# The layout of the moving score operand in an attention and feed-forward layer: Q in runs of 32 bytes, K spaced as before

## The chip, the cores and the metric

The kernel runs on one core of a Trainium2 chip. The metric is the device time of one launch in microseconds (us); the median of three runs before the change is 1847.9 us (1847.12 to 1848.06).

## What is computed

The input is 8 x 1024 tokens of 512 channels. Attention here is within one token, between its 16 heads of 32 channels: for every token a 16 x 16 score matrix.

```python
def attn(x):                                   # x is the layer-normed input
    qkv = (x @ W_qkv + b_qkv).reshape(B, N, 3, 16, 32)
    q, k, v = qkv[:, :, 0] * 32 ** -0.5, softmax(qkv[:, :, 1], axis=-1), qkv[:, :, 2]
    a = einsum('bnhd,bngd->bnhg', q, k)
    return einsum('bnhg,bngd->bnhd', a, v).reshape(B, N, 512)

xn = layernorm(x)
out = x + attn(xn) + ternary_linear(gelu(ternary_linear(xn, w_up)), w_down)   # 512 -> 2048 -> 512
```

## The kernel before

Tokens go in 16 groups of 4 tiles of 128 tokens. Values enter TensorE as f16 pairs, a high and a low part. For each tile K and Q are transposed on TensorE by a permutation matrix (`turn_qk`), copied from PSUM to `rows` by ScalarE (`qk_out`), spread over partitions by DMA into `KT` and `QT` (`spread_k`, `spread_q`), and read back by `scores`: one 128 x 128 matmul for each octet of 8 tokens, with K stationary and Q moving, four of them to a piece. VectorE masks each piece (only the blocks of one token with itself count), ScalarE and GpSimd split it into high and low parts, and `weigh` multiplies it with V. In each group these pieces are put between the projections (`project`), the up matmuls (`up`) and the down matmuls (`down`) in a fixed order on TensorE, tile 0 and 1 of the attention running while tiles 2 and 3 are projected, the rest during `down`. `scores` of one piece waits for the mask of the piece before.

Of the kernel before, what the change touches and what calls it, by code (L numbers as in the profile page):

```python
# [23 lines left out]
ALU = mybir.AluOpType  # L24
# [3 lines left out]
F16 = mybir.dt.float16  # L28
U32 = mybir.dt.uint32

P = 128
# [28 lines left out]
def layer_kernel(nc, x, w_qkv, b_qkv, w_up, w_down, out):  # L60
# [10 lines left out]
    PAIRS = FC // 2  # L71
    PAIRED = HEADS // 2
    OCT = P // 8
    assert C == 512 and D == 32 and FC == 16 and CC == 4

    x_groups = x.rearrange("a b c -> (a b) c").rearrange("(s i p) c -> s p i c", i=TILES, p=P)
# [2 lines left out]
    with ExitStack() as ctx:  # L79
        def sb(name, shape, dt):  # L80
            return ctx.enter_context(nc.sbuf_tensor(name, shape, dt))
# [4 lines left out]
        def sem(name):  # L86
# [6 lines left out]
        bias = sb("bias", [P, 3, C], F32)  # L93
        ident = sb("ident", [P, P], F16)
        minus_ident = sb("minus_ident", [P, P], F16)
        order = sb("order", [P, P], F16)
        ident32 = sb("ident32", [P, P], F32)
        blocks = sb("blocks", [P, P], F32)
        parity = sb("parity", [P, 2], F32)
# [40 lines left out]
        KT, QT, V16, af, a_hi, a_lo = (work[n] for n in ("KT", "QT", "V16", "af", "a_hi", "a_lo"))  # L140
        kr, qr, vr, v1, o0, o1, o2, K16, Q16, rows = (
            work[n] for n in ("kr", "qr", "vr", "v1", "o0", "o1", "o2", "K16", "Q16", "rows"))
# [79 lines left out]
        def wait_if_any(engine, semaphore, value):  # L222

            if not isinstance(value, int) or value > 0:
                engine.wait_ge(semaphore, value)
# [4 lines left out]
        @block.sync  # L230
        def _(sp):
            sp.dma_start(x_next[:], x_groups[0]).then_inc(x_loaded, 16)
            sp.dma_start(bias_rows[:], b_qkv.rearrange("(p n) -> p n", p=P)).then_inc(bias_rows_in, 16)
            for c in range(CC):
                sp.dma_start(pre["wqkv"][:, c], w_qkv[c * P:(c + 1) * P, :]).then_inc(wqkv_in[c], 16)
            sp.dma_start(bias[:].rearrange("p a b -> p (a b)"),
                         b_qkv.rearrange("(a n) -> a n", a=1).partition_broadcast(P)).then_inc(bias_in, 16)
            for c in range(4):
                sp.dma_start(pre["wup"][:, 4 * c:4 * c + 4],
                             w_up.rearrange("(f p) c -> p f c", p=P)[:, 4 * c:4 * c + 4]).then_inc(wup_in[c], 16)  # L240
            for c in range(CC):
                sp.dma_start(pre["wdn"][:, c], w_down[c * P:(c + 1) * P, :]).then_inc(wdn_in[c], 16)

            def spread_k(s, i):

                sp.wait_ge(rows_out, 8 * s + 2 * i + 1)
                src = rows[:, 0].rearrange("p (x n) -> p x n", x=8)
                dst = KT[:, i % 2].rearrange("p (x a n) -> p a x n", x=8, a=2)
                for a in range(2):
                    for row in (0, 2 * D):  # L250
                        sp.dma_start(dst[row:row + 2 * D, a], src[2 * D * a:2 * D * (a + 1)]).then_inc(kT_in[i % 2], 16)

            def spread_q(s, i):

                sp.wait_ge(rows_out, 8 * s + 2 * i + 2)
                src = rows[:, 1].rearrange("p (x n) -> p x n", x=8)
                dst = QT[:, i % 2].rearrange("p (x a n) -> p a x n", x=8, a=2)
                for a in range(2):
                    at = 2 * D * a
                    sp.dma_start(dst[0:2 * D, a], src[at:at + 2 * D]).then_inc(qT_in[i % 2], 16)  # L260
                    sp.dma_start(dst[2 * D:3 * D, a], src[at + D:at + 2 * D]).then_inc(qT_in[i % 2], 16)
                    sp.dma_start(dst[3 * D:4 * D, a], src[at:at + D]).then_inc(qT_in[i % 2], 16)

            def group(s, more):
                spread_k(s, 0)
                spread_q(s, 0)
                if more:
                    sp.wait_ge(res_ready, 4 * s + 4)
                    sp.wait_ge(xf_ready, 4 * s + 4)
                    sp.dma_start(x_next[:], x_groups[s + 1]).then_inc(x_loaded, 16)  # L270
                for i in range(1, TILES):
                    spread_k(s, i)
                    spread_q(s, i)
                for i in range(TILES):
                    sp.wait_ge(final_ready, 4 * s + i + 1)
                    sp.dma_start(out_tiles[s, i], xres[:, i]).then_inc(stored, 16)

            group(0, True)
            with sp.Fori(1, GROUPS - 1) as s:
                group(s, True)  # L280
            group(GROUPS - 1, False)
            sp.wait_ge(stored, 64 * GROUPS)
# [3 lines left out]
        def _(pe):  # L286
# [62 lines left out]
            def turn_qk(s, i, j):  # L349

                n = 2 * i + j
                pe.wait_ge((klo_ready, qlo_ready)[j], 4 * s + i + 1)
                if n >= 2:
                    pe.wait_ge(rows_out, 8 * s + n - 1)
                for m in range(PAIRED):
                    src = (K16, Q16)[j][:, m].rearrange("p a n -> p (a n)")
                    last = pe.transpose(tp[j][:, m * P:(m + 1) * P], src, order[:])  # L357
                last.then_inc(qk_turned, 1)

            def scores(s, i, j):  # L360

                n = 4 * i + j
                if j == 0:
                    pe.wait_ge(kT_in[i % 2], 128 * s + 64 * (i // 2) + 64)
                    pe.wait_ge(qT_in[i % 2], 192 * s + 96 * (i // 2) + 96)
                wait_if_any(pe, af_ready, 16 * s + n)

                k_oct, q_oct = (t[:, i % 2].rearrange("p (i c l) -> p i l c", i=2, l=8)[:, j // 2] for t in (KT, QT))
                for m in range(4):
                    last = pe.matmul(sc[:, m], k_oct[:, 4 * (j % 2) + m], q_oct[:, 4 * (j % 2) + m], start=True, stop=True)  # L370
                last.then_inc(sc_done, 1)

            def weigh(s, i, j):
# [85 lines left out]
                        if more and (i, g) in turned:  # L459
                            turn_x(s + 1, turned[i, g])  # L460

            pe.wait_ge(consts_made, 7)
            for i in range(TILES):
                turn_x(0, i, first=True)
            pe.wait_ge(xT_ready, TILES)
# [16 lines left out]
        def _(dve):  # L482
            def own_token():

                dve.wait_ge(consts_made, 7)
                dve.tensor_reduce(parity[:], ident32[:].rearrange("p (a u) -> p u a", u=2), AX.X,
                                  ALU.add).then_inc(blocks_ready, 1)
                dve.wait_ge(blocks_ready, 1)
                b3 = blocks[:].rearrange("p (a u) -> p a u", u=2)
                dve.tensor_tensor(b3, b3, parity[:].unsqueeze(1).broadcast_to([P, P // 2, 2]),  # L490
                                  ALU.mult).then_inc(blocks_ready, 1)
                dve.wait_ge(blocks_ready, 2)
# [322 lines left out]
        def _(act):  # L815
# [49 lines left out]
            def qk_out(s, i, j):  # L865
                if j == 0:
                    wait_if_any(act, sc_done, 16 * s + 4 * max(i - 1, 0))
                act.wait_ge(qk_turned, 8 * s + 2 * i + j + 1)

                tiles = 2 * s + (i - 1) // 2 + 1  # L870
                wait_if_any(act, (kT_in, qT_in)[j][(i - 1) % 2], (64, 96)[j] * tiles)
                act.copy(rows[:, j].rearrange("p (x m t) -> p x m t", x=8, m=PAIRED),  # L872
                         tp[j][:].rearrange("p (m x t) -> p x m t", x=8, m=PAIRED)).then_inc(rows_out, 1)

            def gelu(s, f):
                p = f // 2
# [138 lines left out]
        def _(pool):  # L1015
            def prepare():
                pool.memset(ident32[:], 1.0).then_inc(consts_step, 1)
                pool.memset(ident[:], 1.0).then_inc(consts_step, 1)
                pool.memset(order[:], 1.0).then_inc(consts_step, 1)
                pool.memset(minus_ident[:], -1.0).then_inc(consts_step, 1)  # L1020
                pool.memset(blocks[:], 1.0 / K_SCALE).then_inc(consts_step, 1)
                pool.memset(half[:], 0.5).then_inc(consts_made, 1)
                pool.wait_ge(consts_step, 5)
                pool.affine_select(out=ident32[:], in_=ident32[:], compare_op=ALU.is_equal, fill=0.0, base=0,
                                   pattern=[[-1, P]], channel_multiplier=1).then_inc(consts_made, 1)
                pool.affine_select(out=ident[:], in_=ident[:], compare_op=ALU.is_equal, fill=0.0, base=0,
                                   pattern=[[-1, P]], channel_multiplier=1).then_inc(consts_made, 1)
                pool.affine_select(out=minus_ident[:], in_=minus_ident[:], compare_op=ALU.is_equal, fill=0.0, base=0,
                                   pattern=[[-1, P]], channel_multiplier=1).then_inc(consts_made, 1)
                for i in range(2):  # L1030
                    o3 = order[:, 64 * i:64 * i + 64].rearrange("p (q u l) -> p q u l", q=4, u=2)
                    pool.affine_select(out=o3, in_=o3, compare_op=ALU.is_equal, fill=0.0, base=-16 * i,
                                       pattern=[[-32, 4], [-1, 2], [-2, 8]],
                                       channel_multiplier=1).then_inc(consts_made, 1)
                b3 = blocks[:].rearrange("p (a b) -> p a b", b=32)

                pool.affine_select(out=b3, in_=b3, compare_op=ALU.is_ge, fill=0.0, base=0,
                                   pattern=[[-32, 4], [0, 32]], channel_multiplier=1).then_inc(consts_step, 1)
                pool.wait_ge(consts_step, 6)
                pool.affine_select(out=b3, in_=b3, compare_op=ALU.is_ge, fill=0.0, base=31,  # L1040
                                   pattern=[[32, 4], [0, 32]],
                                   channel_multiplier=-1).then_inc(consts_made, 1)
# [148 lines left out]
```

## Time and profile before

| what | value |
|---|---|
| median of three runs | 1847.9 us |
| span of the profiled execution | 1846.1 us |
| TensorE matmul (PE) busy | 1800.1 us, 98% |
| TensorE weight load (PEld) busy | 947.7 us, 51% |
| VectorE (DVE) busy | 1413.6 us, 77% |
| ScalarE (ACT) busy | 1088.4 us, 59% |
| GpSimd (POOL) busy | 997.5 us, 54% |
| chain that ended last: share of PE, and of its score matmuls (L370) | 94%, 13% |
| share of 16 DMA engines taken by packets | 22.9% |

The chain is followed back from the last instruction, at each step to what released it. Busy times of matmuls overlap in the pipeline, so one matmul's mean duration is longer than the pace at which they follow each other. The granted TensorE clock is full throughout.

### The profile page before, as it was taken

The numbers are of one execution on the slowest core, as the hardware profiler recorded it, in microseconds if no ns is written. First come the engines' busy times: TensorE is split into PE (matmuls) and PEld (weight loads), VectorE is DVE, ScalarE is ACT, GpSimd is POOL, SyncE is SP. The second block draws the span as 40 slices with busy tenths as digits, with TensorE's granted clock in tenths as the row PEclk, the third lists the DMA queues.
The fourth block names the chain that finished last, engine by engine and source line by source line (L and its number), as shares of the span: only waits on it lengthen the run. The fifth ranks groups of instructions, "written<-read, shape, count | busy, mean of one in ns | idle before, by whom it ended". The sixth has DMA issues, their size and how long they took to land.

```text
span 1846.1 us, 32768 instructions
## 1 busy us (share of the span) xinstructions
PE 1800.1 (98%) x11328; PEld 947.7 (51%) x11328; DVE 1413.6 (77%) x2018; ACT 1088.4 (59%) x1520; POOL 997.5 (54%) x868
## 2 busy tenths in 40 slices
PE   1999999999999999999999999999999999999999
PEld 0555454555545555454555545555454554545554
DVE  7787786868868687786868878687786868868675
ACT  4774656647465574755647465574655746566573
POOL 2165573745737365573645737456473654737455
PEclk9999999999999999999999999999999999999999
DMA  7021221303122131222203122131221313122021
GB/s 290 17 76 47 69 58 57 68 23 80 50 66 57 30 80 45 68 51 58 68 27 80 51 63 57 33 81 45 68 51 41 77 35 79 46 68 57 24 67 47
DMA packets 293630, 113.43 MB, mean 61 GB/s; under 512 B 274016, under 2 KB 274016, under 8 KB 293088
## 3 DMA queue, kind: packets, MB, share of 16 engines
q1 hardware_dynamic: 293600, 113.04, 22.9%
q8 instruction: 18, 0.29, 0.1%
q14 instruction: 12, 0.10, 0.0%
HBM read 29.10 MB, written 16.78 MB: 25 GB/s over the span
## 4 chain that ended last, share of the span: by engine, by line
PE 94%; DVE 3%; issue 2%; ACT 1%; DMA 0%; POOL 0%; DVEq 0%; ACTq 0%; POOLq 0%
PE proj L328 26%; PE ud L398 24%; PE ud L345 23%; PE sc L370 13%; PE ov L381 3%; PE tp L357 3%; PE tp L315 2%; DVE region L671 0%; PE ud L408 0%; DVE region L680 0%; PE tp L302 0%; DVE region L618 0%; DMA x_next<-in_L_attn_x_dram 0%; ACT region L879 0%; ACT wdT L843 0%
## 5 line engine op out<-in xcount | busy, mean ns | idle before, releaser
L328 PE MATMUL proj<-wq,xT 128*128 128x512 f16 x2304 | 531.7, 380 | 20.5 <-issue 20.5
L398 PE MATMUL ud<-wdT,region 128*128 128x512 f16 x2048 | 501.1, 380 | 0.0
L345 PE MATMUL ud<-xT,wuT 128*128 128x512 f16 x2048 | 480.0, 379 | 2.0 <-ACT region L879 2.0
L1089 POOL TENSOR_TENSOR region<-region 128x512 f16<-128x512 f32 x256 | 325.6, 1277 | 122.7 <-ACT region L916 122.1
L328 PEld LDWEIGHTS proj<-wq,xT 128*128 128x128 f16 x2304 | 225.8, 99 | 288.6 <-issue 23.5
L345 PEld LDWEIGHTS ud<-xT,wuT 128*128 128x128 f16 x2048 | 198.1, 99 | 219.2 <-ACT region L879 3.8
L916 ACT CAST region<-region 128x512 f16<-128x512 f32 x256 | 159.2, 622 | 248.2 <-DVE region L660 248.2
L398 PEld LDWEIGHTS ud<-wdT,region 128*128 128x128 f16 x2048 | 192.0, 100 | 186.0
L370 PE MATMUL sc<-region 128*128 128x128 f16 x1024 | 281.6, 410 | 2.3 <-DVE region L660 2.1
L1100 POOL TENSOR_TENSOR region<-region 128x512 f32<-128x512 f32 x112 | 143.0, 1276 | 234.5 <-DVE region L680 234.5
L671 DVE TENSOR_SCALAR region<-region 128x1024 f16<-128x1024 f32 x128 | 134.8, 1053 | 167.7 <-ACT region L879 167.7
L660 DVE TENSOR_TENSOR region<-sc,blocks 128x512 f32<-128x512 f32 x256 | 172.7, 674 | 62.7 <-PE sc L370 60.3
L673 DVE SCALAR_TENSOR_TENSOR region<-region 128x1024 f16<-128x1024 f32 x128 | 210.6, 1646 | 4.4
L1069 POOL TENSOR_TENSOR region<-region,kinv 128x512 f32<-128x512 f32 x64 | 67.1, 1049 | 257.4 <-DVE kinv L639 257.4
L370 PEld LDWEIGHTS sc<-region 128*128 128x128 f16 x1024 | 139.7, 148 | 88.8 <-DVE region L660 23.3
L879 ACT ACTIVATE region<-ud 128x512 f32<-128x512 f32 x256 | 153.0, 598 | 21.9 <-PE ud L345 19.1
L618 DVE SCALAR_TENSOR_TENSOR region<-proj,ln,bias 128x512 f32<-128x512 f32 x192 | 141.5, 737 | 31.3 <-PE proj L328 31.3
L872 ACT COPY region<-tp 128x1024 f16<-128x1024 f16 x128 | 128.7, 1005 | 36.3 <-PE tp L357 36.3
L885 ACT ACTIVATE region<-region 128x1024 f32<-128x1024 f32 x128 | 136.1, 1064 | 7.9
L381 PEld LDWEIGHTS ov<-region 128*128 128x128 f16 x2048 | 94.0, 98 | 56.7
L680 DVE TENSOR_TENSOR region<-region 128x512 f32<-128x512 f32 x128 | 118.0, 922 | 0.0
L894 ACT ACTIVATE region<-region 128x512 f32<-128x512 f32 x64 | 40.5, 633 | 129.4 <-DVE region L629 129.4
(127 smaller groups left out, 2114.1 us busy)
## 6 DMA issues: line engine op xcount, KB each, us to landing
region<-region SPq DMA_DIRECT2D x384, 128.0 KB, 2.9
x_next<-in_L_attn_x_dram SPq DMA_DIRECT2D x16, 1024.0 KB, 5.3
region<-region SPq DMA_DIRECT2D x256, 64.0 KB, 2.3
out_dram<-region SPq DMA_DIRECT2D x64, 256.0 KB, 2.0
region<-in_L_ffn_w_up_dram SPq DMA_DIRECT2D x4, 1024.0 KB, 15.4
region<-in_L_ffn_w_down_dram SPq DMA_DIRECT2D x4, 1024.0 KB, 15.0
region<-in_L_attn_W_qkv_dram SPq DMA_DIRECT2D x4, 768.0 KB, 8.4
bias<-in_L_attn_b_qkv_dram SPq DMA_DIRECT2D x1, 768.0 KB, 11.7
```

The source lines that it names most:

```text
L328: last = pe.matmul(proj[n % 2][:], xT[:, part, c, i * P:(i + 1) * P], wq16[:, wpart, c, col * C:(col + 1) * C], start=(k == 0), stop=(k == ...
L345: last = pe.matmul(ud[f % 2][:], wuT[:, c, f * P:(f + 1) * P], xT[:, part, c, :], start=(c == 0 and part == 0), stop=(c == CC - 1 and part ...
L370: last = pe.matmul(sc[:, m], k_oct[:, 4 * (j % 2) + m], q_oct[:, 4 * (j % 2) + m], start=True, stop=True)
L381: last = pe.matmul(ov[:, n % 8], a[:, n], V16[:, i, :, n * D:(n + 1) * D], start=(k == 0), stop=(k == 1))
L398: last = pe.matmul(ud[i % 2][:], hT[:, part, f, i * P:(i + 1) * P], wdT[:, f, :], start=(f == 0 and part == 0), stop=(f == FC - 1 and part ...
L618: dve.scalar_tensor_tensor(out=dst, in0=proj[n % 2][:], scalar=gain[:, i:i + 1], in1=bias[:, col], op0=ALU.mult, op1=ALU.add).then_inc(pro ...
L660: dve.tensor_tensor(af[:, j % 2].rearrange("p (m n) -> p m n", m=4), sc[:], blocks[:].unsqueeze(1).broadcast_to([P, 4, P]), ALU.mult).then ...
L673: dve.scalar_tensor_tensor(out=dst[1], in0=hp, scalar=H_SCALE, in1=dst[0], op0=ALU.mult, op1=ALU.subtract).then_inc(hlo_ready, 1)
L879: act.activation(hf[:, p % 2, (f % 2) * GT:(f % 2 + 1) * GT], ud[f % 2][:], ACT.Gelu, scale=1.0 / X_SCALE).then_inc(gelu_done, 1)
L916: act.copy(a_hi[:, 4 * j:4 * j + 4].rearrange("p a b -> p (a b)"), af[:, j % 2]).then_inc(ahi_ready, 1)
L1089: pool.tensor_tensor(a_lo[:, 4 * j:4 * j + 4].rearrange("p a b -> p (a b)"), af[:, j % 2], a_hi[:, 4 * j:4 * j + 4].rearrange("p a b -> p ...
L1100: pool.tensor_tensor(hacc, hpart[:, 0] if p == 1 else hacc, hpart[:, p % 2], ALU.add).then_inc(hacc_ready, 1)
```

## The change

Two permutation matrices take the place of one. That of K is the old one. That of Q sorts the tokens by octet, so that after the copy by ScalarE the 16 elements of a token pair and half sit together (32 bytes), and the pieces of one octet are next to each other. The copy of Q reads PSUM in runs of two elements instead of 16. The DMA of Q moves one contiguous piece of 1024 elements per partition instead of eight pieces of 128. The moving operand of `scores` is read as 4 x 2 runs of 16 f16, instead of 128 elements that stand 8 elements apart; the stationary operand is read as before. One more constant is made at the start.

```diff
             def spread_q(s, i):
-                src = rows[:, 1].rearrange("p (x n) -> p x n", x=8)
-                dst = QT[:, i % 2].rearrange("p (x a n) -> p a x n", x=8, a=2)
+                src = rows[:, 1]
+                dst = QT[:, i % 2].rearrange("p (a n) -> p a n", a=2)
...
-                    last = pe.transpose(tp[j][:, m * P:(m + 1) * P], src, order[:])
+                    last = pe.transpose(tp[j][:, m * P:(m + 1) * P], src, (k_order, q_order)[j][:])
...
-                k_oct, q_oct = (t[:, i % 2].rearrange("p (i c l) -> p i l c", i=2, l=8)[:, j // 2] for t in (KT, QT))
+                k_oct = KT[:, i % 2].rearrange("p (i c l) -> p i l c", i=K_SETS, l=K_LANES)
+                q_oct = QT[:, i % 2].rearrange("p (a n q g) -> p n q a g", a=2, n=OCT, q=4)
                 for m in range(4):
-                    last = pe.matmul(sc[:, m], k_oct[:, 4 * (j % 2) + m], q_oct[:, 4 * (j % 2) + m], start=True, stop=True)
+                    n = 4 * j + m
+                    last = pe.matmul(sc[:, m], k_oct[:, n // K_LANES, n % K_LANES], q_oct[:, n], start=True, stop=True)
...
-                act.copy(rows[:, j].rearrange("p (x m t) -> p x m t", x=8, m=PAIRED),
-                         tp[j][:].rearrange("p (m x t) -> p x m t", x=8, m=PAIRED)).then_inc(rows_out, 1)
+                if j == 0:
+                    act.copy(rows[:, 0].rearrange("p (x m t) -> p x m t", x=4 * K_SETS, m=PAIRED),
+                             tp[0][:].rearrange("p (m x t) -> p x m t", x=4 * K_SETS, m=PAIRED)).then_inc(rows_out, 1)
+                else:
+                    act.copy(rows[:, 1].rearrange("p (y m u) -> p y m u", y=P // 2, m=PAIRED),
+                             tp[1][:].rearrange("p (m y u) -> p y m u", y=P // 2, m=PAIRED)).then_inc(rows_out, 1)
...
+                o3 = q_order[:].rearrange("p (n q u) -> p n q u", n=OCT, q=4)
+                pool.affine_select(out=o3, in_=o3, compare_op=ALU.is_equal, fill=0.0, base=0,
+                                   pattern=[[-2, OCT], [-32, 4], [-1, 2]],
+                                   channel_multiplier=1).then_inc(consts_made, 1)
```

Here K_LANES is 8, K_SETS is 2 and OCT is 16, so every expression for K has its old value.

## Rows read from the trace of the kernel before

**Rows 1.** Costliest groups: line, engine, operands, count | busy us, mean ns | idle.
```profile
L370 PEld LDWEIGHTS sc<-region 128*128 128x128 f16 x1024 | 139.7, 148 | 88.8 <-DVE region L660 23.3
...
L381 PEld LDWEIGHTS ov<-region 128*128 128x128 f16 x2048 | 94.0, 98 | 56.7
```

**Rows 2.** Chain in order of time: start us, us, engine, tile, line, instructions.
```profile
901.96 0.23 PE ov L381 x8
...
903.13 0.45 PE tp L357 x8
...
910.78 0.92 PE sc L370 x4
```

**Rows 3.** Busy us (instructions) by stretch: PE, PEld, DVE, ACT, POOL; clock, DMA.
```profile
1009.50:1020.00 10.50, 10.50 (x74) 5.86 (x71) 8.60 (x12) 9.35 (x13) 6.89 (x6) 1.00 0.36 81
...
1028.00:1038.00 10.00, 10.00 (x67) 5.85 (x66) 8.86 (x12) 3.67 (x6) 7.89 (x7) 1.00 0.47 105
1038.00:1048.00 10.00, 10.00 (x74) 5.60 (x73) 8.57 (x26) 2.56 (x5) 7.18 (x7) 1.00 0.07 26
```

More of the change, by code:

```diff
@@ L73, in layer_kernel @@
     OCT = P // 8
+    K_LANES = 8
+    K_SETS = OCT // K_LANES
     assert C == 512 and D == 32 and FC == 16 and CC == 4
@@ L95, in layer_kernel @@
         minus_ident = sb("minus_ident", [P, P], F16)
-        order = sb("order", [P, P], F16)
+        k_order = sb("k_order", [P, P], F16)
+        q_order = sb("q_order", [P, P], F16)
         ident32 = sb("ident32", [P, P], F32)
@@ L246, in spread_k @@
                 sp.wait_ge(rows_out, 8 * s + 2 * i + 1)
-                src = rows[:, 0].rearrange("p (x n) -> p x n", x=8)
-                dst = KT[:, i % 2].rearrange("p (x a n) -> p a x n", x=8, a=2)
+                src = rows[:, 0].rearrange("p (x n) -> p x n", x=4 * K_SETS)
+                dst = KT[:, i % 2].rearrange("p (x a n) -> p a x n", x=4 * K_SETS, a=2)
                 for a in range(2):
@@ L356, in turn_qk @@
                     src = (K16, Q16)[j][:, m].rearrange("p a n -> p (a n)")
-                    last = pe.transpose(tp[j][:, m * P:(m + 1) * P], src, order[:])
+                    last = pe.transpose(tp[j][:, m * P:(m + 1) * P], src, (k_order, q_order)[j][:])
                 last.then_inc(qk_turned, 1)
             def scores(s, i, j):
-                n = 4 * i + j
                 if j == 0:
@@ L365, in scores @@
                     pe.wait_ge(qT_in[i % 2], 192 * s + 96 * (i // 2) + 96)
-                wait_if_any(pe, af_ready, 16 * s + n)
-                k_oct, q_oct = (t[:, i % 2].rearrange("p (i c l) -> p i l c", i=2, l=8)[:, j // 2] for t in (KT, QT))
+                wait_if_any(pe, af_ready, 16 * s + 4 * i + j)
+                k_oct = KT[:, i % 2].rearrange("p (i c l) -> p i l c", i=K_SETS, l=K_LANES)
+                q_oct = QT[:, i % 2].rearrange("p (a n q g) -> p n q a g", a=2, n=OCT, q=4)
                 for m in range(4):
-                    last = pe.matmul(sc[:, m], k_oct[:, 4 * (j % 2) + m], q_oct[:, 4 * (j % 2) + m], start=True, stop=True)
+                    n = 4 * j + m
+                    last = pe.matmul(sc[:, m], k_oct[:, n // K_LANES, n % K_LANES], q_oct[:, n], start=True, stop=True)
                 last.then_inc(sc_done, 1)
@@ L460, in group @@
                             turn_x(s + 1, turned[i, g])
-            pe.wait_ge(consts_made, 7)
+            pe.wait_ge(consts_made, 8)
             for i in range(TILES):
@@ L483, in own_token @@
             def own_token():
-                dve.wait_ge(consts_made, 7)
+                dve.wait_ge(consts_made, 8)
                 dve.tensor_reduce(parity[:], ident32[:].rearrange("p (a u) -> p u a", u=2), AX.X,
@@ L1018, in prepare @@
                 pool.memset(ident[:], 1.0).then_inc(consts_step, 1)
-                pool.memset(order[:], 1.0).then_inc(consts_step, 1)
+                pool.memset(k_order[:], 1.0).then_inc(consts_step, 1)
+                pool.memset(q_order[:], 1.0).then_inc(consts_step, 1)
                 pool.memset(minus_ident[:], -1.0).then_inc(consts_step, 1)
@@ L1022, in prepare @@
                 pool.memset(half[:], 0.5).then_inc(consts_made, 1)
-                pool.wait_ge(consts_step, 5)
+                pool.wait_ge(consts_step, 6)
                 pool.affine_select(out=ident32[:], in_=ident32[:], compare_op=ALU.is_equal, fill=0.0, base=0,
@@ L1029, in prepare @@
                                    pattern=[[-1, P]], channel_multiplier=1).then_inc(consts_made, 1)
[L1030 to L1033, printed above, removed]
+                o3 = k_order[:].rearrange("p (i q u l) -> p i q u l", i=K_SETS, q=4, u=2)
+                for i in range(K_SETS):
+                    pool.affine_select(out=o3[:, i], in_=o3[:, i], compare_op=ALU.is_equal, fill=0.0,
+                                       base=-2 * K_LANES * i, pattern=[[-32, 4], [-1, 2], [-2, K_LANES]],
                                        channel_multiplier=1).then_inc(consts_made, 1)
+                o3 = q_order[:].rearrange("p (n q u) -> p n q u", n=OCT, q=4)
+                pool.affine_select(out=o3, in_=o3, compare_op=ALU.is_equal, fill=0.0, base=0,
+                                   pattern=[[-2, OCT], [-32, 4], [-1, 2]],
+                                   channel_multiplier=1).then_inc(consts_made, 1)
                 b3 = blocks[:].rearrange("p (a b) -> p a b", b=32)
@@ L1038, in prepare @@
                                    pattern=[[-32, 4], [0, 32]], channel_multiplier=1).then_inc(consts_step, 1)
-                pool.wait_ge(consts_step, 6)
+                pool.wait_ge(consts_step, 7)
                 pool.affine_select(out=b3, in_=b3, compare_op=ALU.is_ge, fill=0.0, base=31,
```

## Prediction

> TensorE bounds the kernel where the change acts: in the shown stretches it is busy all the time, and the chain of waits passes through nothing else. The change rewrites the read of the moving score operand. Of Q, every column stood 16 bytes from the last; afterwards it comes in runs of 32 bytes. K, the stationary operand, keeps its spacing.
>
> Four score matmuls of 128 columns take 0.92 us, so 230 ns each; eight transposes of 128 columns take 0.45 us, so 56 ns each [rows 2]. I hold the spaced moving read to be the difference. If the runs of 32 bytes stream like the transposes, the spaced weight load is what remains. A score load takes 148 ns against 98 ns [rows 1]; eight weighing matmuls with unspaced loads pass in 0.23 us [rows 2], so a load costs at most 29 ns of pace there, and the spaced one about 50 more, 79 ns. A score matmul then costs about 80 ns, or 135 if load and stream do not overlap. By the count of 1,024 [rows 1] that removes 150 x 1,024 = 154 us, or 97 us.
>
> Not all of it reaches the end. VectorE, which masks every score, is busy 8.60 of 10.5 us, then 17.4 of 20 us [rows 3]; eight score pieces lie in those 20 us, and taking 0.6 us from each leaves 15 us for 17.4 us of VectorE work. TensorE will start to wait for masks and what follows them. Per group of tokens I take 2.5 us back there and 1 us earlier, out of 9.6; 16 groups keep 6.1 us each, 98 us. The DMAs of Q get larger pieces, and the evacuation on ScalarE may take longer, neither on the path.
>
> The strongest way to no gain: the spaced weight load, not the moving read, sets the 230 ns, and the time stays at 1848 us.
>
> I predict 1750 us, 8 in 10 between 1712 and 1795. Chances: faster 0.93, within 0.2% 0.05, slower 0.02.

## The result and the profile after

The kernel after took 1807.2 us (median of four runs, 1806.7 to 1808.4) beside 1848.0 us before on the same chip: a ratio of 0.978, 95% interval 0.9766 to 0.9794, or 41 us less. I had forecast 98 us less. The span of the profiled execution is 1804.9 us.

The page after, engines and the 40 slices of TensorE:

```profile
PE 1653.0 (92%) x11328; PEld 862.7 (48%) x11328; DVE 1408.7 (78%) x2018; ACT 1083.2 (60%) x1520; POOL 995.3 (55%) x870
...
PE   1989999899998999999899898999999999898998
```

TensorE works 147.1 us less (1800.1 to 1653.0), and the span falls by only 41.2 us (1846.1 to 1804.9). So TensorE stands idle 105.9 us more. The work went away, near the 154 us that were forecast; most of it came back as waiting.

The costliest groups after, those that answer to [rows 1], and the score matmuls themselves:

```profile
L374 PE MATMUL sc<-region 128*128 128x128 f16 x1024 | 113.6, 234 | 101.0 <-DVE region L664 100.6
...
L374 PEld LDWEIGHTS sc<-region 128*128 128x128 f16 x1024 | 92.9, 150 | 171.4 <-DVE region L664 152.7
L385 PEld LDWEIGHTS ov<-region 128*128 128x128 f16 x2048 | 92.0, 98 | 69.0 <-issue 19.4
```

The weight load is as long as before, 150 ns against 148. The score matmul went from 410 ns to 234 ns, much like a transpose (220 ns). Now there are 101 us of idle time just before these matmuls, released by the mask on VectorE (L664).

What answers to [rows 2] is read best from the timeline of TensorE after (start us, us, line, tile, count, idle before and releaser):

```profile
978.82 0.41 PE L374 MATMUL sc<-region 128*128 128x128 f16 x4
979.06 1.89 PE L348 MATMUL ud<-xT,wuT 128*128 128x512 f16 x8
982.22 0.46 PE L374 MATMUL sc<-region 128*128 128x128 f16 x4 [1.27 <-DVE region L664]
982.52 1.89 PE L348 MATMUL ud<-xT,wuT 128*128 128x512 f16 x8
```

From the start of four score matmuls to the start of the next line it is 0.24 us (979.06 less 978.82), so 60 ns each, and 0.30 us after a wait. Before it was 0.92 us. The second piece of the two waited: TensorE stood still 1.27 us before it. A wait also bares the end of the matmuls in front of it: eight up matmuls last 1.89 us, but where nothing waits the next line starts 1.73 us after them (984.25, where the next projection starts, less 982.52).

What answers to [rows 3], two stretches of the same group of tokens after, the end of the projections and the down matmuls (busy us of PE, PEld, DVE, ACT, POOL):

```profile
965.00:1004.00 39.00, 35.32 (x236) 18.30 (x234) 32.57 (x42) 26.75 (x37) 23.85 (x21) 1.00 0.31 81
1004.00:1048.00 44.00, 40.91 (x328) 22.35 (x327) 33.94 (x58) 19.95 (x29) 29.11 (x26) 1.00 0.16 48
```

TensorE misses 3.7 us in the first stretch and 3.1 us in the second. Before, it missed nothing in either. VectorE is busy 84% of the first stretch, so its instructions alone do not fill it; it also waits there for ScalarE, as the next section shows. The granted clock is full (1.00).

Who waited on TensorE in all, after:

```profile
PE sc L374 <- DVE region L664: 100.6, 124, 2.8
PE proj L331 <- issue: 20.7, 1, 20.7
PE tp L318 <- POOL xs L1073: 17.9, 3, 15.0
PE ov L385 <- ACT region L918: 7.0, 15, 0.5
```

The wait for masks was 2.1 us before. The second and third line are the start of the kernel and have not changed. 98.5 us more for masks and 7.0 us for the weighing matmuls make 105.5 of the 105.9 us.

### The profile page after: what moved, and what is told of

The parts are those of the page before. It is cut to its first block, busy times and chain, and to the rows that moved or that the text cites. A ratio compares the mean times of both kernels' runs of the same rounds, so it can differ in the third digit from the quotient of the medians.

```text
span 1804.9 us, 32770 instructions
## 1 busy us (share of the span) xinstructions
PE 1653.0 (92%) x11328; PEld 862.7 (48%) x11328; DVE 1408.7 (78%) x2018; ACT 1083.2 (60%) x1520; POOL 995.3 (55%) x870
## 2 busy tenths in 40 slices
DMA packets 178942, 113.43 MB, mean 63 GB/s; under 512 B 142944, under 2 KB 142944, under 8 KB 178400
## 4 chain that ended last, share of the span: by engine, by line
issue 28%; POOL 27%; PE 19%; DVE 19%; ACT 7%; POOLq 0%; DMA 0%; DVEq 0%; ACTq 0%
POOL region L1102 10%; PE ud L402 8%; PE proj L331 5%; DVE region L675 5%; POOL region L1113 4%; POOL region L1097 4%; DVE region L684 4%; PE ud L348 3%; ACT region L887 3%; DVE region L622 3%; POOL region L1087 2%; POOL region L1091 2%; POOL region L1078 2%; POOL xs L1073 1%; DVE region L654 1%
## 5 line engine op out<-in xcount | busy, mean ns | idle before, releaser
L1102 POOL TENSOR_TENSOR region<-region 128x512 f16<-128x512 f32 x256 | 327.8, 1285 | 85.4 <-ACT region L924 84.7
L348 PEld LDWEIGHTS ud<-xT,wuT 128*128 128x128 f16 x2048 | 193.9, 98 | 206.8 <-ACT region L887 3.8
L1113 POOL TENSOR_TENSOR region<-region 128x512 f32<-128x512 f32 x112 | 142.4, 1271 | 234.2 <-DVE region L684 234.2
L675 DVE TENSOR_SCALAR region<-region 128x1024 f16<-128x1024 f32 x128 | 134.2, 1048 | 167.6 <-ACT region L887 167.6
L402 PEld LDWEIGHTS ud<-wdT,region 128*128 128x128 f16 x2048 | 184.3, 98 | 163.4
L677 DVE SCALAR_TENSOR_TENSOR region<-region 128x1024 f16<-128x1024 f32 x128 | 210.5, 1645 | 4.4
L374 PE MATMUL sc<-region 128*128 128x128 f16 x1024 | 113.6, 234 | 101.0 <-DVE region L664 100.6
L664 DVE TENSOR_TENSOR region<-sc,blocks 128x512 f32<-128x512 f32 x256 | 171.6, 670 | 13.7 <-PE sc L374 13.7
L374 PEld LDWEIGHTS sc<-region 128*128 128x128 f16 x1024 | 92.9, 150 | 171.4 <-DVE region L664 152.7
L887 ACT ACTIVATE region<-ud 128x512 f32<-128x512 f32 x256 | 152.6, 596 | 19.8 <-PE ud L348 18.9
L1091 POOL TENSOR_TENSOR region<-region 128x512 f16<-128x512 f32 x64 | 81.4, 1272 | 61.5 <-ACT region L912 61.5
```

Of the source, the lines that this page charges most:

```text
L348: last = pe.matmul(ud[f % 2][:], wuT[:, c, f * P:(f + 1) * P], xT[:, part, c, :], start=(c == 0 and part == 0), stop=(c == CC - 1 and part ...
L374: last = pe.matmul(sc[:, m], k_oct[:, n // K_LANES, n % K_LANES], q_oct[:, n], start=True, stop=True)
L402: last = pe.matmul(ud[i % 2][:], hT[:, part, f, i * P:(i + 1) * P], wdT[:, f, :], start=(f == 0 and part == 0), stop=(f == FC - 1 and part ...
L664: dve.tensor_tensor(af[:, j % 2].rearrange("p (m n) -> p m n", m=4), sc[:], blocks[:].unsqueeze(1).broadcast_to([P, 4, P]), ALU.mult).then ...
L675: dve.tensor_scalar(dst[0], hp, H_SCALE, None, ALU.mult).then_inc(hhi_ready, 1)
L677: dve.scalar_tensor_tensor(out=dst[1], in0=hp, scalar=H_SCALE, in1=dst[0], op0=ALU.mult, op1=ALU.subtract).then_inc(hlo_ready, 1)
```

## Why is the mask late? Two theories

The timeline of VectorE after, around the wait of 1.27 us:

```profile
975.81 0.63 DVE L664 TENSOR_TENSOR region<-sc,blocks 128x512 f32<-128x512 f32 x1
976.36 0.74 DVE L622 SCALAR_TENSOR_TENSOR region<-proj,ln,bias 128x512 f32<-128x512 f32 x1
978.73 0.73 DVE L675 TENSOR_SCALAR region<-region 128x1024 f16<-128x1024 f32 x1 [1.63 <-ACT region L887]
979.50 2.07 DVE L677 SCALAR_TENSOR_TENSOR region<-region 128x1024 f16<-128x1024 f32 x1
981.49 0.68 DVE L664 TENSOR_TENSOR region<-sc,blocks 128x512 f32<-128x512 f32 x1
982.09 0.68 DVE L684 TENSOR_TENSOR region<-region 128x512 f32<-128x512 f32 x1
```

The scores of one piece were there at about 979.2 us (978.82 and 0.41). VectorE, which runs its instructions in the order of the program, had by then waited 1.63 us for a Gelu of ScalarE (L887), then split the hidden values (L675, L677), and only at 981.49 us masked the piece. The next piece may not start before, since there is one score bank. That is the theory of VectorE's order and work.

VectorE's own rhythm in this stretch is that of the kernel before. Two such masks, one tile apart, with the wait for Gelu between them, before and after:

```profile
1000.85 0.68 DVE L660 TENSOR_TENSOR region<-sc,blocks 128x512 f32<-128x512 f32 x1
...
1017.84 0.73 DVE L671 TENSOR_SCALAR region<-region 128x1024 f16<-128x1024 f32 x1 [1.63 <-ACT region L879]
...
1020.60 0.68 DVE L660 TENSOR_TENSOR region<-sc,blocks 128x512 f32<-128x512 f32 x1
```
```profile
981.49 0.68 DVE L664 TENSOR_TENSOR region<-sc,blocks 128x512 f32<-128x512 f32 x1
...
998.45 0.73 DVE L675 TENSOR_SCALAR region<-region 128x1024 f16<-128x1024 f32 x1 [1.63 <-ACT region L887]
...
1001.20 0.68 DVE L664 TENSOR_TENSOR region<-sc,blocks 128x512 f32<-128x512 f32 x1
```

They stand 19.75 us apart before and 19.71 us after. In the mean of the 16 groups VectorE needs 38.0 us from the start of a group's first mask to that of its ninth before, and 37.9 us after, and its waits for Gelu sum to 167.7 us before and 167.6 us after. In this stretch the faster score matmuls let TensorE arrive earlier and wait; they did not bring VectorE forward.

The rival comes from the chain that ended last:

```profile
issue 28%; POOL 27%; PE 19%; DVE 19%; ACT 7%; POOLq 0%; DMA 0%; DVEq 0%; ACTq 0%
POOL region L1102 10%; PE ud L402 8%; PE proj L331 5%; DVE region L675 5%; POOL region L1113 4%; POOL region L1097 4%; DVE region L684 4%; PE ud L348 3%; ACT region L887 3%; DVE region L622 3%; POOL region L1087 2%; POOL region L1091 2%; POOL region L1078 2%; POOL xs L1073 1%; DVE region L654 1%
```

It gives GpSimd the largest share of all engines, and its first entry is L1102, the low part of the masked scores. A mask waits for that instruction of two pieces before, because there are two buffers for masked scores. By this theory the masks are late because GpSimd frees the buffers late.

## Experiments

**The moving read alone.** Everything of the change stays but the read of the matmul:

```diff
-                q_oct = QT[:, i % 2].rearrange("p (a n q g) -> p n q a g", a=2, n=OCT, q=4)
+                q_oct = QT[:, i % 2].rearrange("p (i c l) -> p i l c", i=K_SETS, l=K_LANES)
...
-                    last = pe.matmul(sc[:, m], k_oct[:, n // K_LANES, n % K_LANES], q_oct[:, n], start=True, stop=True)
+                    last = pe.matmul(sc[:, m], k_oct[:, n // K_LANES, n % K_LANES], q_oct[:, n // K_LANES, n % K_LANES], start=True, stop=True)
```

> The changed kernel, with one thing put back: the score matmul reads its moving operand at a spacing of 8 elements (16 bytes) again. The new order of Q in memory, its copy and its DMA stay, so the matmul reads other columns than it should. If the moving read alone is what the change bought, four score matmuls take 0.92 us again instead of 0.24 us, TensorE hardly waits for masks, and the time is that of before, 1846 to 1850 us. If the smaller number of DMA packets or the other form of ScalarE's copy has a part in the 41 us, the time stays below 1840 us.

Measured: 1847.6 us beside 1848.1 us before, ratio 0.9997 (0.9987 to 1.0007). Its page and its waits:

```profile
PE 1800.1 (97%) x11328; PEld 947.5 (51%) x11328; DVE 1413.4 (77%) x2018; ACT 1087.9 (59%) x1520; POOL 999.2 (54%) x870
...
L374 PE MATMUL sc<-region 128*128 128x128 f16 x1024 | 281.6, 410 | 2.2 <-DVE region L664 2.1
```

The matmul is at 410 ns again, TensorE at the 1800.1 us of before, the wait for masks at 2.1 us. The whole gain hangs on the moving read. The new permutation, the copy and the larger DMA pieces, which fell from 293,630 packets to 178,942, gave and cost nothing that is seen.

**Four buffers for masked scores.** The mask's wait for GpSimd moves two pieces back (the diff leaves out the larger buffer and the smaller bias that make room for it):

```diff
-                wait_if_any(dve, alo_ready, 16 * s + max(n - 1, 0))
-                dve.tensor_tensor(af[:, j % 2].rearrange("p (m n) -> p m n", m=4), sc[:],
+                wait_if_any(dve, alo_ready, 16 * s + max(n - 3, 0))
+                dve.tensor_tensor(af[:, j % 4].rearrange("p (m n) -> p m n", m=4), sc[:],
```

> The changed kernel with four buffers instead of two for the masked scores, so that a mask no longer has to wait until GpSimd has made the low part of the piece two before it. To make room, one row of bias serves K, Q and V (two rows of bias are left out). Theory of GpSimd (the chain of waits of the changed kernel names it for 27% of the span): masks are late because GpSimd has not freed the buffer; the 101 us in which TensorE waits for masks shrink to under 50 us and the time falls to about 1750 to 1780 us. Theory of VectorE's order: the masks are late because other VectorE work stands ahead of them in program order; the time stays at 1803 to 1811 us, and the wait at 95 to 105 us.

Measured: 1806.4 us, ratio 0.9776 (0.9759 to 0.9792), the time of the changed kernel. Its waits on TensorE:

```profile
PE sc L374 <- DVE region L663: 102.1, 125, 2.8
PE proj L331 <- issue: 20.1, 1, 20.1
```

GpSimd's freeing of these buffers holds nobody. The changed kernel's trace says so too: VectorE stood idle 13.7 us before masks, all of it for the scores, none for GpSimd. The chain followed back from the end named what ran last at each step, not what would shorten the kernel. Other waits for GpSimd were not tested by this.

**Three masks earlier.** Of the sixteen masks of a group, three go ahead of the low part of the split (L677):

```diff
                 dve.tensor_scalar(dst[0], hp, H_SCALE, None, ALU.mult).then_inc(hhi_ready, 1)
+                if between is not None:
+                    mask(s, *between)
...
-                    h_parts(s, 2 * n)
-                    mask_quarter(2)
+                    h_parts(s, 2 * n, (n - 2, 2) if n >= 2 else None)
...
-                    h_parts(s, 2 * n + 1)
+                    h_parts(s, 2 * n + 1, (2, 0) if n == 3 else None)
                     h_squares(s, 2 * n + 1)
-                mask(s, 2, 0)
```

> The changed kernel with three of the sixteen masks of a group moved ahead on VectorE: that of piece 2 of tiles 0 and 1, and that of piece 0 of tile 2, now stand between the high-part and the low-part instruction of the feed-forward split and no longer behind the low part. No work is added or left out. Theory of order: the three longest waits of TensorE in a group (1.3, 1.0 and 1.3 us) go, up to 58 us in 16 groups; some comes back at the next mask, so the time falls to 1755 to 1785 us. Theory of throughput: VectorE has too much work in that stretch, whatever the order, the waits move to the next mask or to the up matmuls, and the time stays within 5 us of 1807 us.

Measured: 1784.5 us, ratio 0.9659 (0.9643 to 0.9676), 22.7 us less than the changed kernel, at the weak end of what the order theory expected and outside the 5 us that were given to a pure throughput limit. Its waits on TensorE, and the low part of the split:

```profile
PE sc L374 <- DVE region L664: 57.4, 76, 2.8
PE ud L412 <- POOL region L1113: 29.3, 16, 2.0
PE proj L331 <- issue: 21.1, 1, 21.1
```
```profile
L679 DVE SCALAR_TENSOR_TENSOR region<-region 128x1024 f16<-128x1024 f32 x128 | 184.6, 1442 | 2.8
```

The wait for masks fell by 43.2 us. A new one of 29.3 us appeared, 16 times, once a group: the transposes of the sums of squares (L412) now wait for GpSimd's additions (L1113), whose input on VectorE stands behind the moved mask. TensorE's idle time fell by 13.5 us (151.9 to 138.4), and its busy time by 9.3 us.

But the order is not all that differs. VectorE's busy time fell as well, by 31.4 us (1408.7 to 1377.3) with the same instructions, 25.9 us of it in the low part of the split, which took 1442 ns in the mean in place of 1645. At the rate of the next experiment, 87.5 us for 130.0 us of VectorE's time, 31.4 us are worth about 21 us by estimate, nearly all of the 22.7. So the run shows that the waits at moved masks go and others come; that the order gains time by itself it does not show.

**Less work on VectorE.** The low part of the split is filled with zeros, made from the f16 high part by a cheaper instruction, so the low part is left out of the result:

```diff
-                dve.scalar_tensor_tensor(out=dst[1], in0=hp, scalar=H_SCALE, in1=dst[0],
-                                         op0=ALU.mult, op1=ALU.subtract).then_inc(hlo_ready, 1)
+                dve.tensor_scalar(dst[1], dst[0], 0.0, None, ALU.mult).then_inc(hlo_ready, 1)
```

> The changed kernel with VectorE's costliest instruction (the low part of the hidden values, 128 of them, 1.65 us each) replaced by a cheaper one that writes zeros from the f16 high part; the low part is left out of the result. If VectorE is what holds the masks, its busy time falls by 130 us or more, TensorE's wait for masks falls from 101 us to under 40 us and the time to 1690 to 1750 us. If something else holds them (GpSimd or ScalarE), the time stays above 1790 us.

Measured: 1719.7 us (two runs, 1719.2 to 1720.3), ratio 0.9308 (0.9289 to 0.9326). Its page and its waits:

```profile
PE 1638.3 (95%) x11328; PEld 863.5 (50%) x11328; DVE 1278.7 (74%) x2018; ACT 1090.1 (63%) x1520; POOL 980.3 (57%) x870
...
L677 DVE TENSOR_SCALAR region<-region 128x1024 f16<-128x1024 f16 x128 | 108.5, 848 | 4.4
```
```profile
PE sc L374 <- DVE region L664: 28.8, 64, 0.8
PE proj L331 <- issue: 21.0, 1, 21.0
```

VectorE's busy time fell by 130.0 us, 102.0 of them in the edited instruction, the wait for masks from 100.6 to 28.8 us, the time by 87.5 us. So the time that VectorE's work takes ahead of the masks is what took back most of the gain. The same edit was not run on the kernel before; there TensorE waited only 2.1 us for masks.

## Why the direction was right and the size was wrong

The main cause of the measured outcome: four score matmuls passed in 0.24 us in place of 0.92 us, which took 147 us of work from TensorE, and 106 us of that came back as idle time, because TensorE now waits for VectorE's masks (2.1 us before, 100.6 us after). 41 us were left.

**The spaced moving read is what costs: right.** With the spacing of 16 bytes put back in the matmul's moving read alone, and all else of the change kept, the kernel took 1847.6 us, the time of before. The Trainium skill, page "SBUF — State Buffer", section "Door 1: The DMA port swizzle", in its remark on cachelines, says that "consecutive accesses to the same 16-byte line hit full bandwidth", and that crossing to a new line costs. The trace agrees: with each column in its own 16 bytes matmuls of 128 columns followed each other every 230 ns, with eight columns in each 16 bytes every 60 ns. The same remark lets one stride over up to 8 bf16 for free; taken as a spacing of 8 elements of two bytes, that is the slow case here, and the measurement decides.

**The spaced weight load would hold the matmul at 80 ns or more: wrong, and small.** Its duration stayed at 150 ns, yet four matmuls passed in 0.24 us, 60 ns each, beside 56 ns for a transpose with an unspaced load. In the stream the load is hidden. That made the gross gain larger than forecast, 0.68 us a piece in place of 0.6, or 174 us for 256 pieces that need not wait.

**"Per group of tokens I take 2.5 us back there and 1 us earlier": this is the step that failed.** The forecast kept 6.1 of 9.6 us a group; measured were 2.6 us kept of 10.9. In the group shown, TensorE stood still 3.1 us in the stretch of the down matmuls, near the forecast of 2.5, and 3.7 us in that of the projections before it, against 1. Over the 16 groups 105.9 us were lost to idle time, 6.6 a group, where 3.5 had been forecast. And the work saved was smaller than the number of pieces times 0.68 us: TensorE's busy time fell by 147 us, not by 174. The 27 us between them go with the waits. A piece that waited takes 0.30 us in place of 0.24, and the end of the matmuls before it, 0.16 us, is bared; 0.22 us for each of 124 waits are 27 us. In a kernel with less work on VectorE, told below, 64 waits make 14 us by this count, and 12 were measured (162 us less than before the change, not 174). The forecast had no term for these bared ends.

Why the first stretch was misjudged: I compared sums of work. VectorE was busy 8.6 of 10.5 us there, so it seemed to have room. But it runs in program order: the mask stood behind a wait for Gelu and 2.8 us of other work, and TensorE could not start the next piece, since there is one score bank. VectorE with its waits for ScalarE needed 38.0 us from the first to the ninth mask of a group before the change, and 37.9 us after it. The slow score matmuls had just filled that time on TensorE: in the mean of the groups the first eight pieces and the matmuls between them took 38.7 us, and afterwards 37.5, so of the 5.4 us that those eight pieces gave up only 1.2 were kept.

With the low part of the split made cheaper on VectorE, so that its busy time fell by 130 us, the kernel took 1719.7 us, 88 us less, and the wait for masks fell from 100.6 to 28.8 us. That the time of VectorE's work holds the masks is shown by this. With three of sixteen masks moved ahead of that instruction, none added or left out, the kernel took 1784.5 us, 23 us less; but VectorE's busy time fell by 31 us there too, which is enough to account for it, so what the order is worth alone stays open. What a shorter wait for Gelu would give, 167.6 us of VectorE's time, was not tested either. The forecast for the down matmuls, 2.5 us, rests in part on a miscount: seven score pieces start in the 20 us that it looked at, not eight. That it came near 3.1 is no proof of the sum behind it.

**The rival that the chain of waits suggested** was that GpSimd frees the buffers of the masked scores late. With four buffers in place of two the kernel took 1806.4 us, beside 1807.2. So that was not the reason.

**The copy on ScalarE may take longer: it hardly did.** In the changed kernel it takes 1011 ns in the mean for Q, in runs of two elements, and 1002 ns for K, in runs of 16; before, both took 1005. The way in which the time would not have changed, that the weight load sets the pace, is ruled out by the same 60 ns.

## What to carry to other kernels

When a change takes time from the engine that bounds, look at each instruction that it waits for, and ask where on the other engine that one stands in program order; the sum of that engine's busy time over a stretch hides it. Ask as well how long the other engine's round, its own waits included, takes already before the change: where it is as long as the bounding engine's, little can be kept. Here 41 of 147 us were. Less work on the engine that lags paid 88 us more; another order came with shorter work, so its own worth is not known, and a second score bank was not run. A chain followed back from the end can name a gate that holds nobody: look for idle time with that releaser before giving it an experiment.

## What the runs showed of the hardware that was not expected

A weight load of 128 x 128 f16 with columns 16 bytes apart takes 150 ns in the trace against 98 ns for an unspaced one, and still lets four matmuls of 128 columns pass in 0.24 us. The same spacing on the moving side makes it 0.92 us.

The same VectorE instruction, the low part of the split, took 1.65 us in the mean in the changed kernel, and 1.44 us when a mask was put before it in three of its eight places in a group. In the changed kernel it takes 1.23 us at four of the eight places and 2.06 us at the other four; at these four, in all 16 groups, a GpSimd subtraction is running when it starts, and at the places of 1.23 us none is. First the changed kernel, then the one with the moved masks:

```profile
998.59 1.61 POOL L1087 TENSOR_TENSOR region<-region 128x512 f16<-128x512 f32 x1
...
999.21 2.06 DVE L677 SCALAR_TENSOR_TENSOR region<-region 128x1024 f16<-128x1024 f32 x1
```
```profile
986.35 1.61 POOL L1087 TENSOR_TENSOR region<-region 128x512 f16<-128x512 f32 x1
...
986.98 0.69 DVE L664 TENSOR_TENSOR region<-sc,blocks 128x512 f32<-128x512 f32 x1
987.59 1.45 DVE L679 SCALAR_TENSOR_TENSOR region<-region 128x1024 f16<-128x1024 f32 x1
```

The VectorE instruction ends 1.07 us after the end of the subtraction in the first (1001.27 less 1000.20) and 1.08 us after it in the second (989.04 less 987.96), though it began 0.62 and 1.24 us into it. At all such places of both kernels this distance is 1.07 to 1.09 us. That fits a VectorE that gets nowhere with this instruction until the running subtraction has ended; no run tested it by moving the subtraction. In the kernel with the moved masks the instruction took 25.9 us less in all.
